# A spectral attention kernel: other buffers for the products, narrow odd products, and a weight conversion placed earlier

### What is the reference?

```
corr = ifft(fft(q) * conj(fft(k))).real          # along the 512 positions
w, idx = top_k(corr, int(2 * log(512)))          # 12 lags per channel
w = softmax(w)
out = sum_i w_i * v[min(idx_i + pos, L - 1)]      # shifted copies, clipped at the last row
x = x + out
```

### Which lines change?

The change has six parts.

1. Correlation products are written to `eo` and `cr` (the buffers of the scores, free at that time) and no more to `mr` and `mi`. The first output product then needs no `cp_sum`.
2. The odd output products: real sums go to `wd` (128 x 2048), imaginary to `mr` (128 x 2048), and the products with the value spectrum alone to `cr`, as two instructions of 128 x 1024 in place of four of 128 x 512. Their sum and difference (two instructions of 128 x 512) read `cr` alone, where one operand was in PSUM.
3. PE's correlation writes its four tiles to banks 2, 3, 0, 1 and not 0, 1, 2, 3. Its first two tiles wait for the first two even output products, its last two for all four. Context and value spectra use the same turned order of banks.
4. ACT: storing the spectra has two waits on `oprod` of its own, and no more the one for all eight; the exponentials stand ahead of the high part of u.
5. The conversion of the second half row stands earlier on SP, ACT and DVE.
6. `weight_scales` is cut in two: the largest weight at the end of batch 3, the scale behind the next group's correlation products. Batch 4 is written out and no more part of DVE's loop.

```diff
@@ POOL, corr_sums and out_sums
-                        nc.gpsimd.tensor_tensor(cp[:, 0::2, :], mr[:, 0::2, :], mr[:, 1::2, :], ALU.add).then_inc(cp_sum, 1)
-                        nc.gpsimd.tensor_tensor(cp[:, 1::2, :], mi[:, 1::2, :], mi[:, 0::2, :], ALU.subtract).then_inc(cp_sum, 1)
+                        nc.gpsimd.tensor_tensor(cp[:, 0::2, :], eo[:, 0::2, :], eo[:, 1::2, :], ALU.add).then_inc(cp_sum, 1)
+                        nc.gpsimd.tensor_tensor(cp[:, 1::2, :], cr[:, 1::2, :], cr[:, 0::2, :], ALU.subtract).then_inc(cp_sum, 1)
...
-                        for h in range(2):
+                        for h, (re, im) in enumerate(((mr, mi), (wd, mr))):
...
@@ ACT, store_spectrum
+                        even, odd = TURN[0], TURN[2]
+                        if later(b, g) and later(b, g - 1):
+                            act.wait_ge(oprod, 8 * m - 12)
                         act.wait_ge(spec, 4 * m + 1)
...
+                        if later(b, g) and later(b, g - 1):
+                            act.wait_ge(oprod, 8 * m - 8)
                         act.wait_ge(spec, 4 * m + 4)
@@ PE, correlation
-                        if later(b, g):
-                            pe.wait_ge(oprod, 8 * m - 4)
-                        else:
+                        if not later(b, g):
                             pe.wait_ge(v_out, 4)
                         for j in range(CT):
+                            if later(b, g):
+                                pe.wait_ge(oprod, 8 * m - (6 if j < 2 else 4))
@@ DVE, corr_products
-                        if later(b, g) and later(b, g - 1):
-                            dve.wait_ge(op_sum, 6 * m - 6)
...
-                        nc.vector.tensor_tensor(mr[:, 0:2, :], ps[:, 4:6, :], spe[:, k, 0, 0:2, :], ALU.mult).then_inc(cprod, 1)
+                        nc.vector.tensor_tensor(eo[:, 0:2, :], ps[:, 4:6, :], spe[:, k, 0, 0:2, :], ALU.mult).then_inc(cprod, 1)
+                        if later(b, g):
+                            dve.wait_ge(exp_ok, 4 * m)
+                        nc.vector.tensor_tensor(cr[:, 0:2, :], ps[:, 4:6, :], spe[:, k, 0, 1:3, :], ALU.mult).then_inc(cprod, 1)
...
@@ DVE, products_odd (new; the even products are as they were, without the wait on cp_sum)
+                        dve.wait_ge(w_spec, 8 * n + 8)
+                        nc.vector.tensor_tensor(wd[:, :, :].rearrange(split, a=2), both, spo[:, k, :, :, :], ALU.mult).then_inc(oprod, 1)
+                        dve.wait_ge(cp_sum, 2 * n + (4 if lead else 2))
+                        nc.vector.tensor_tensor(cr[:, 0:2, :], ps[:, 4:6, :], spo[:, k, 1, :, :], ALU.mult).then_inc(oprod, 1)
+                        nc.vector.tensor_tensor(cr[:, 2:4, :], ps[:, 4:6, :], spo[:, k, 1, ::-1, :], ALU.mult).then_inc(oprod, 1)
+                        dve.wait_ge(op_sum, 6 * n + 1)
+                        nc.vector.tensor_tensor(mr[:, :, :].rearrange(split, a=2), both, spo[:, k, :, ::-1, :], ALU.mult).then_inc(oprod, 1)
                         dve.wait_ge(oprod, 8 * n + 7)
+                        nc.vector.tensor_tensor(op[:, 1, OR, :], cr[:, 0, :], cr[:, 1, :], ALU.add).then_inc(hi_sum, 1)
+                        nc.vector.tensor_tensor(op[:, 1, OI, :], cr[:, 2, :], cr[:, 3, :], ALU.subtract).then_inc(hi_sum, 1)
@@ DVE, top_lags
+                        if later(b, g):
+                            dve.wait_ge(hi_sum, 2 * m)
...
+                        if convert:
+                            weights_rest(*convert, 1)
                         dve.wait_ge(z_ok, 4 * m + 4)
                         if later(b, g):
                             dve.wait_ge(wt_spec, 4 * m)
+                            dve.wait_ge(op_sum, 6 * m - 1)
```

More of the change, by code:

```diff
@@ L690, in corr_to_sbuf @@
                             act.wait_ge(corr_spec, 4 * m + j + 1)
[L691 removed]
+                            nc.scalar.activation(eo[:, j, :], ps[:, TURN[j], :], ACT.Copy).then_inc(corr_out, 1)
                     def exponentials(b, g):
@@ L767, in step @@
                             corr_to_sbuf(*ahead(b, g, 1))
+                        if convert:
+                            weights_high(b, g, 1)
                         if more:
-                            act.wait_ge(oprod, 8 * n + 8)
                             store_spectrum(*ahead(b, g, 2), 1)
                             store_spectrum(*ahead(b, g, 2), 0)
+                        if lead:
+                            exponentials(*ahead(b, g, 1))
                         if far:
@@ L774, in step @@
                         if lead:
-                            exponentials(*ahead(b, g, 1))
                             sums_of_top(*ahead(b, g, 1))
                             divide_w(*ahead(b, g, 1))
-                        if convert:
-                            weights_high(b, g, 1)
-                        else:
+                        if not convert:
                             sum_of_weights(b, g)
@@ L831, in forward_u @@
                             for i, (tab, val) in enumerate(((high, uh[:, row, :]), (rest, uh[:, row, :]), (high, cgl[:, k, row, :]))):
-                                last = nc.tensor.matmul(ps[:, kind, :], tab, val, start=(fresh and r == 0 and i == 0),
+                                last = nc.tensor.matmul(ps[:, TURN[kind], :], tab, val, start=(fresh and r == 0 and i == 0),
                                                         stop=(r == 1 and i == 2), skip_group_check=not fresh)
@@ new lines, in products_even @@
+                        if later(b, g):
+                            dve.wait_ge(op_sum, 6 * n)
+                        dve.wait_ge(w_spec, 8 * n + 4)
+                        nc.vector.tensor_tensor(mr[:, :, :].rearrange(split, a=2), both, spe[:, k, :, 0:2, :], ALU.mult).then_inc(oprod, 1)
+                        nc.vector.tensor_tensor(mi[:, :, :].rearrange(split, a=2), both, spe[:, k, :, 1:3, :], ALU.mult).then_inc(oprod, 1)
+                        nc.vector.tensor_tensor(mhr[:, :, :], ps[:, 0:2, :], spe[:, k, 1, 0:2, :], ALU.mult).then_inc(oprod, 1)
@@ L1055, in add_output, with step @@
                                                            in1=xv[:, t, :], op0=ALU.mult, op1=ALU.add).then_inc(out_add, 1)
-                    def step(b, g, lead, convert):
+                    def step(b, g, lead, convert, first=False):
                         w_rest(b, g)
@@ L1060, in step @@
                             corr_products(*ahead(b, g, 1))
+                        if first:
+                            weight_scales()
                         if convert:
                             weights_rest(b, g, 0)
-                        out_products(b, g, lead)
+                        products_even(b, g)
+                        products_odd(b, g, lead)
                         if lead:
-                            top_lags(*ahead(b, g, 1))
+                            top_lags(*ahead(b, g, 1), (b, g) if convert else None)
+                        elif convert:
+                            weights_rest(b, g, 1)
                         add_output(b, g)
-                        if convert:
-                            weights_rest(b, g, 1)
                     dve.wait_ge(tab_hi, 1)
@@ L1078, in _ @@
                             step(b, g, True, False)
-                    weight_scales()
-                    with dve.Fori(B // 2, B - 1) as b:
+                    largest_weight()
+                    for g in range(GPB):
+                        step(B // 2, g, True, True, g == 0)
+                    with dve.Fori(B // 2 + 1, B - 1) as b:
                         for g in range(GPB):
```

93 lines of the change are left out of this document (37 added, 56 removed).

### What did one profiled run look like?

The page is one execution under the profiler, slowest core; times in us unless marked ns, Lnnn a source line. Parts: engine busy times, 40 slices in busy tenths (PEclk is TensorE's granted clock), DMA queues, the critical chain, the costliest instruction groups (busy, mean ns, idle before and its releaser), DMA issues. The chain is left out here.

```text
span 3573.3 us, 39189 instructions
## 1 busy us (share of the span) xinstructions
PE 3239.1 (91%) x15104; PEld 1781.9 (50%) x15104; DVE 1834.3 (51%) x2621; ACT 1130.7 (32%) x1784; POOL 1643.6 (46%) x760
## 2 busy tenths in 40 slices
PE   7599999999988888888887599999999999999999
PEld 4355555555545454545554244444444444444444
DVE  4277777777777676767676323232322323232321
ACT  1556556555555454544442101010100101010100
POOL 0677877877868585767672311122211122221111
PEclk9799999999999999899998799999999999999999
DMA  7124233333343434332412731111111111111110
GB/s 313 68 98 147 86 136 131 103 136 120 108 144 111 136 122 136 109 123 89 133 61 94 227 100 59 55 45 49 59 57 59 46 41 54 56 60 56 59 47 25
DMA packets 126457, 344.63 MB, mean 96 GB/s; under 512 B 7744, under 2 KB 24256, under 8 KB 108864
## 3 DMA queue, kind: packets, MB, share of 16 engines
q1 hardware_dynamic: 126272, 341.96, 27.8%
HBM read 253.59 MB, written 88.34 MB: 96 GB/s over the span
## 5 line engine op out<-in xcount | busy, mean ns | idle before, releaser
L1316 PE MATMUL ps<-w_hi,h_hi 128*128 128x512 f16 x2048 | 780.8, 381 | 18.2 <-issue 18.2
L1317 PE MATMUL ps<-w_lo,h_hi 128*128 128x512 f16 x2048 | 780.2, 381 | 0.0
L1318 PE MATMUL ps<-w_hi,h_lo 128*128 128x512 f16 x2048 | 779.6, 381 | 0.0
L1209 POOL TENSOR_TENSOR xt<-xt,vl 128x2048 f32<-128x2048 f32 x32 | 144.1, 4502 | 1017.5 <-DMA xt<-x_scratch 750.6
L898 PE MATMUL ps<-it,cp 128*128 128x256 f32 x1024 | 292.0, 455 | 193.4 <-DVE mhi L1006 185.5
L908 PE MATMUL ps<-op,it 128*128 128x512 f32 x1024 | 446.4, 594 | 16.5 <-DVE op L1016 16.5
L1423 DVE SCALAR_TENSOR_TENSOR xt<-ps,w_back,xt 128x512 f32<-128x512 f32 x128 | 96.0, 750 | 628.0 <-PE ps L1318 626.8
L898 PEld LDWEIGHTS ps<-it,cp 128*128 128x128 f32 x1024 | 236.3, 234 | 252.1 <-DVE mhi L1006 157.4
L840 PE MATMUL ps<-wt,fp 128*128 128x512 f16 x1536 | 339.7, 381 | 6.4 <-DVE wt L981 6.4
L1316 PEld LDWEIGHTS ps<-w_hi,h_hi 128*128 128x128 f16 x2048 | 201.1, 98 | 257.6 <-issue 30.5
L1318 PEld LDWEIGHTS ps<-w_hi,h_lo 128*128 128x128 f16 x2048 | 201.3, 98 | 244.4 <-issue 4.8
(11 more groups left out here) (163 smaller groups left out, 5668.4 us busy)
## 6 DMA issues: line engine op xcount, KB each, us to landing
cg<-ctx SPq DMA_DIRECT2D x32, 1024.0 KB, 5.2
xg<-x SPq DMA_DIRECT2D x32, 1024.0 KB, 7.7
xv<-x SPq DMA_DIRECT2D x32, 1024.0 KB, 5.6
x_scratch<-xv SPq DMA_DIRECT2D x32, 1024.0 KB, 4.4
xt<-x_scratch SPq DMA_DIRECT2D x32, 1024.0 KB, 4.9
out<-xt SPq DMA_DIRECT2D x32, 1024.0 KB, 3.9
xrow<-x SPq DMA_DIRECT2D x24, 1024.0 KB, 4.9
xrow<-w SPq DMA_DIRECT2D x16, 1024.0 KB, 4.9
```

The costliest lines, as they stand in the source:

```text
L1209: nc.gpsimd.tensor_tensor(xt[:, k, :], xt[:, k, :], vl[:, :], ALU.add).then_inc(vl_ok, 1)
L1316: nc.tensor.matmul(ps[:, c, :], h_hi[:, k, i, :], w_hi[:, i, cols], start=(i == 0), stop=False)
L1317: nc.tensor.matmul(ps[:, c, :], h_hi[:, k, i, :], w_lo[:, i, cols], start=False, stop=False)
L1318: last = nc.tensor.matmul(ps[:, c, :], h_lo[:, k, i, :], w_hi[:, i, cols], start=False, stop=(i == KT - 1))
```

### What were the times without the change?

| | |
|---|---|
| median of 3 runs | 3581.42 us (3580.63 to 3584.15) |
| the profiled execution | 3575.05 us, span of its instructions 3573.3 us |
| PE busy | 3239.1 us, 91% of the span, 15104 matmuls |
| DVE busy | 1834.3 us, 51% |
| ACT busy | 1130.7 us, 32% |
| POOL busy | 1643.6 us, 46% |
| PE waiting before L898, released by DVE L1006 | 185.5 us |

### What happened to the run time?

New time over old: 0.9358, so faster.

The changed kernel takes 3355.74 us (median of 4 runs, 3352.99 to 3358.64) against 3582.78 us of the kernel before in the same session: a ratio of 0.9358, 95% interval 0.9332 to 0.9384. The profiled execution took 3352.99 us with a span of 3351.2 us, 222.1 us less than the 3573.3 us of before.

What follows compares the result with a forecast made beforehand. PE was nearest the limit, held back by DVE's shared-buffer wait and, when converting, the late `wc` load. Gains 81.3 + 142.8 + 4.8 - 6 + 9 = 231.9 us, from 3581.42, gave 3349 us; range 3322 to 3420.

Steps and rivals of the forecast that it cites:

- rival A: Score chain becomes the limit: its worst case in every group, both conversions at 3.12 us on DVE; 3408 us; chance 0.12.
- converting half: 14 steps that also convert weights, 1073.7 to 1912.3 us: 49.7 us in place of 59.90, gain 142.8 us.
- step between: The 59.8 us step between the two halves: POOL's stall stays, 55 us expected, gain 4.8 us (bounds 0 and 9).
- last group: 79.7 us: DVE's wait for `wc` ends earlier, odd products lose their 1.6 us wait; gain 9 us (bounds 2 and 12).
- first half: 15 steps from 196 to 1013.9 us: PE never waits, 49.11 us in place of 54.53, gain 81.3 us.
- loop: DVE's stall at the one remaining loop return, uncovered: 4.4 us and the clock, loss of 6 us (bounds 0 and 12).
- T: Moment when PE's first 24 weight-spectra matmuls are done, about 679.2 us; even products start then, not at 681.46.
- score chain: From L1023 on DVE to `wd`: ready at T + 34.9, at worst T + 37.8, against PE's output end at T + 36.95.
- Exponentials ahead of u: On ACT: this order shortens ACT's share, so the score chain is taken as hidden by 2 us, not 0.8 late.
- B: `wc` holds the spectra on ACT: stores and load take 6 us more, converting groups 53.6 us; 3404 us; chance 0.08.
- C: Slower than before: load 20 us late, PE stands between context and value spectra in converting groups; 3645 us; chance 0.04.
- D: No change: even products start as before because another wait ends at the same time; 3581 us; chance 0.02.

Runs made afterwards that it cites:

- e3: Changed kernel with DVE's wait on `cp_sum` back ahead of the even products and all four correlation tiles waiting for all four even products; 3521.79 us.
- e4: Changed kernel with the conversion of the second half row back in its old place on SP, ACT and DVE; 3464.19 us.
- e6: Changed kernel with one PSUM operand again in the odd sums, the `mr` product made ahead of them, and POOL allowed to start on it sooner; 3328.88 us.
- e5: Changed kernel with the rest of the second half row (L966) moved out of the score chain, behind `wd`; 3355.40 us.
- e9: e6 with POOL's reduction of the largest weight over partitions replaced by a 128x1 addition, which changes the computation; 3322.93 us.
- e11: e6 with the reduction replaced by a 128x1 addition and the first load of `wc` issued at the kernel's start; 3314.80 us.
- e8: Changed kernel with ACT's exponentials back behind the high part of u; 3357.89 us.
- e12: Changed kernel with POOL's last sum of pairs (L580, 128x1024) made in two instructions of 128x512; 3354.74 us.
- e1: Changed kernel with DVE's wait on `cp_sum` put back ahead of the even products; 3432.17 us.

### Why was the prediction right, and where its terms were off?

Predicted 3349 us, measured 3355.74; the forecast case came, with one rival's mechanism in half of it. PE's wait ahead of its transposes, which the prediction named as a sign of rival A, stands in every converting step.

That the sum is as near as it is, 222.1 us between the two traces for 231.9, is in part luck. The converting half brought 20.9 us less than forecast, the step between 2.4 and the last group 4.3 less; against that the first half brought 4.2 more, of the loss of 6 at the loop hardly any came, and 7.6 us came from outside the stretches of the sum.

*First half: 81.3 forecast, 85.5 measured.* The mechanism was right step by step: DVE starts at T, PE waits no more, the clock stays at 1.00, and e3 shows that these two waits are the whole gain. PE's own need was put at 49.11 and is 48.83: correlation with spectra 17.81 (17.92 taken), query 5.18, weight spectra 10.36 (10.53), output and transposes as taken.

*The score chain.* Forecast at T + 34.9 against PE's T + 36.95; measured 36.09 against 36.5. The term that was off is the turns with POOL: the two sums and the folding behind them. 2.4 us was taken for the sums and 1.0 on top for the folding, 3.3 and 2.0 were measured; so 1.9 of the two microseconds of slack went there. It stayed hidden in the first half by 0.4 us.

*Converting half: 142.8 forecast, 121.9 measured.* This is the term that failed, by 20.9 us. Part 5 works as said (ACT's wait for `wc` 2.8 us in 14 steps, and 97 us of this half by e4). I had weighed the contention on the rest of the half row, but against the arrival of `wc` only, and took 0.6 us a step for it. I did not count that this instruction now stands inside the score chain, with 1.64 us (up to 2.94), on top of a chain whose slack the sums had used. That is rival A's mechanism, and its place; A's price of 6.9 us gained a step was too dark (8.7 measured), and its loss in the first half did not come. e6 shows by removal that the slack lost on the sums and the folding is what lets the chain come late: with it back PE hardly waits, L966 still inside the chain and longer (3.07 us), and the step is 49.16. e5 shows that moving L966 alone cures little, 0.47 us a step.

*Step between: 4.8 forecast, 2.4 measured.* POOL's standstill stayed, as forecast: 7.43 and 6.67 us on either side of the reduction, 6.07 and 7.14 before. But before 5.3 of the 6.07 were a wait for DVE's largest weight, and now 1.7 of the 7.43 are. PE waits 8.39 us, where 4 was taken. e9 to e11 show the cause and the order of the two limits.

*Loop return: a loss of 6 forecast, under 1 found.* The stall of the earlier trace rows on L981 is 4.44 and 4.53 us at two returns before. At the one return that is left, from batch 5 to 6, DVE (now L993) still stands:

```profile
1379.92 2.48 DVE L993 SCALAR_TENSOR_TENSOR wt<-ps,wt 128x512 f16<-128x512 f32 x4 [2.11 <-ACT wt L732]
```

ACT had the first tile ready at about 1376.8 us and DVE was free at 1377.8, so nothing that the trace shows held it for these 2.11 us (2.43 in e6). The failed part is "uncovered": DVE's next instruction waits 1.24 us more for PE, and in e6, where little else disturbs them, the two steps at that place are together 0.8 us longer than usual. Why the stall is half as long is open.

*Last group: 9 forecast, 4.7 measured.* DVE's 12.37 us behind `wc` are gone (ACT still waits 12.21 us for it, while DVE goes on with the products), but PE waits 5.14 us for `wd` and 11.54 for DVE's odd sums (L1022), where it waited 4.46 and 16.53 before. With the sums from PSUM in e6 the latter is 9.75 us, so their price is 1.8 of it.

*Exponentials ahead of u.* I let this part choose between the two ends of the score chain. e8 shows that it moves nothing: the choice was right by luck, since ACT's 0.73 us ahead of `wd` is the same in before and after.

Rivals B (the spectra held by `wc`) and C did not show: PE has no wait between context and value spectra. D is excluded.

### What carries over to other kernels?

Price a wait on PE with its clock: a wait of 1.5 us made a step of the first half 1.85 us longer, one of 3.8 us made it 5.8 longer. When two causes end the same wait, removing one alone shows little (here 1.8 and 3.6 us of 8.7), so judge them together. Before an instruction loses its PSUM operand, look at what GpSimd runs beside it: in this trace the cost is what is left of GpSimd's instruction, not a factor, and a microsecond won ahead of one turn may be given back at the next.

### What did the runs show of the hardware that was not expected?

- DVE instructions with both operands in SBUF and GpSimd sums take turns by whole instructions: an addition of 128x512 took 1.3 to 2.9 us beside GpSimd and 0.68 in every group with one operand in PSUM; a folding of 128x1024 takes 1.22 us where it does not wait for POOL, and mostly 2.0 to 2.3 or 3.2 to 3.4 where it does.
- The standstill of GpSimd around the one reduction over partitions was 7.43 and 6.67 us in the changed kernel, 7.78 and 11.43 in e6, 8.78 and 11.32 in e12, for 0.38 us of work. Each part runs from a MODIFY_POOL_CONFIG; the one at the start of POOL's loop, at 1169.13 us, is followed by no standstill (0.32 us). What makes the second part vary is open.
- Waits of 1.5 to 1.7 us on PE were followed by a granted clock of 1.00. Of three waits of 2.7 to 2.8 us two were followed by 0.65 (over 5 us) and one by 1.00, and waits of 2.4 us in e1 were followed by either. Waits of 3.7 us and more in the first half of e3 were all followed by 0.80 (over 8.5 us), while the kernel before has one of 3.78 us with 1.00 behind it.
- DVE stood still at a return of its loop for 4.44 and 4.53 us before, 2.11 us in the changed kernel and 2.43 in e6, all in the converting half. At the returns in the first half it did not (before, it is idle there for 0.5 us at most ahead of L981), so that the loop is the cause is not shown.
